# One transformer block on eight cores: the order of work in the passage from the attention to the feed-forward part

## The chip, the cores and the metric
The kernel runs on the 8 cores of one Trainium2 chip. Each core takes one of the 8 sequences of the batch (512 tokens of 512 values) and all the weights; the cores exchange nothing. The metric is the device time of the slowest core in microseconds (us).

## The reference
A block with modulated layer norms: an attention-like part (RWKV) and a feed-forward part with ternary weights. What matters here is what stands between the two and at the start of the second.

```python
mod = (_silu(L0_c) @ L0_wmod).reshape(L0_c.shape[0], 6, 1, -1)
sa, ca, ga, sb, cb, gb = (mod[:, 0], mod[:, 1], mod[:, 2], mod[:, 3], mod[:, 4], mod[:, 5])
# ga and gb are kept away from zero
h = _layernorm(x, axis=-1) * (1 + ca) + sa
x = x + ga * _L0_attn_ref(h, ...)          # ends in rwkv @ Wo.T
h = _layernorm(x, axis=-1) * (1 + cb) + sb
x = x + gb * _L0_ffn_ref(h, ...)
# _L0_ffn_ref: wq = ternary_quant(w) by groups of 64: scale = mean |w|, values -scale, 0, scale
#   gate, up = split(h @ wq_gu.T); hn = rms_norm(silu(gate) * up); return hn @ wq_p.T
```

## The kernel before
The program is written by hand, one instruction queue for each engine, and each queue runs in the order in which its block of the source is written. Semaphores join the queues. An engine that waits holds up all that stands behind in its queue.

**Tokens.** The 512 tokens are four tiles of 128 rows (t = 0 to 3), or two halves of 256 columns (n = 0, 1): half 0 is tiles 0 and 1. After the attention's last product (line 533) four banks hold the result by tokens, with channels along the row. For the feed-forward part the normalised rows have to be turned so that channels are on the partitions. The work for this is:
- VectorE: residual(t) adds the bank to xs (line 1169), stats_2(t) takes the row statistics (line 945), variance joins them for two tiles (lines 951, 953), row_shift(n) makes the shift of a half (line 1178).
- GpSimd: root(2) and root(3) give rstd for half 0 and half 1 (line 1314).
- ScalarE: normalize_half(n) writes the two normalised tiles of a half (line 847). It waits for row_shift(n).
- TensorE: rows_2(n) turns the two tiles of a half (line 545), 8 transposes into banks of their own for each half.
- ScalarE: columns_2 applies the modulation (line 840), four columns of 256 tokens for each half. It is run twice for each: once with a rounded result h2 (the high part, h2_hi_ready) and once in full precision, h2f. It waits for the modulation values CB[k], which VectorE makes (line 963), and for the transposes.
- VectorE: split_h2_lo(n) takes the difference of both as the low part (line 1185). h2f has room for one half, so the h2f columns of half 1 wait for the splits of half 0.
- TensorE: first_tiles(half, part) multiplies a half of the tokens with the first gate and up weights (line 574): part 0 is the high part of h2, part 1 the low part. The very first one also waits for the quantised weights of block 0 to be placed.

**Weights.** 24 blocks of 128x1024 are quantised in the kernel, while other work runs. For block q ScalarE makes the magnitudes (magnitude, line 712) and the signs (sign_of, line 722); TensorE averages them over groups of 64 (mean_of_groups(q, piece), two pieces for a block, line 476) into the one bank MEAN_BANK; ScalarE reads each piece out (take_mean, line 734). mean_of_groups of a piece waits until the piece before it was read. VectorE then runs, by units of one or two blocks, clamp_scale (989), rest (993), edge (997), value (1001), mask (1007) and signed (1012), or signed_in_place (1019) for units 0, 1 and the last, which writes the result straight into its place. Unit 0 is block 0, unit 1 block 1, unit 2 block 2, unit 3 blocks 3 and 4. clamp_scale(3) waits for all means of block 4. Where the weights aren't placed by VectorE, a transfer of GpSimd's queue widens them into place (widen, line 1326).

**The feed-forward loop.** For j = 0 to 15 TensorE makes the gate and the up tile (up_tile(2j) and up_tile(2j+1), line 558; both of j = 0 are the first_tiles) and the output's share of tile j - 2 (down_tile, line 582), with mean_of_groups of the coming blocks between them. ScalarE takes the SiLU of the gate (line 903), VectorE multiplies (line 1254, hid), ScalarE rounds it (line 874) and squares it (line 887), VectorE takes the low part (split_hid_lo, line 1227).

**Loads.** SyncE's queue loads raw block q (line 421) once the signs of the block that had its place are made. The load of block 12 waits for the signs of block 5.

Of the kernel before, what the change touches and what calls it, by code (L numbers as in the profile page):

```python
# [18 lines left out]
TT = T // P  # L19
# [90 lines left out]
def attn_ffn_block(nc, x, c_row, wmod_t, w_kvr, w_o, blocks, decay_in, first_in, out):  # L110
# [4 lines left out]
    with ExitStack() as ctx:  # L115
# [350 lines left out]
        def _(pe):  # L466
# [98 lines left out]
            def first_tiles(half, part):  # L565

                tokens = slice(half * HALF, (half + 1) * HALF)
                for k in range(KD):

                    pe.wait_ge((h2_hi_ready, h2_lo_ready)[part], half * KD + k + 1)  # L570
                    if half == 0 and part == 0 and k == 0:
                        wait_wq(pe, POSITION["gu", 0])
                    for g in range(2):
                        mm = nc.tensor.matmul(bank[UP_BANKS[g]][:, tokens], wq_gu[:, gu_place(0), k, g, :],
                                              h2[:, part, k, tokens], start=(part == 0 and k == 0),
                                              stop=(part == 1 and k == KD - 1))
                        if half == 1 and part == 1 and k == KD - 1:
                            mm.then_inc(up_filled, 1)
# [70 lines left out]

            pe.wait_ge(x2_ready, 2)  # L650
            first_tiles(0, 0)
            mean_of_groups(4, 1)
            first_tiles(0, 1)
            rows_2(1)
            mean_of_groups(5, 0)
            first_tiles(1, 0)
            first_tiles(1, 1)
# [48 lines left out]
        def _(act):  # L706
# [142 lines left out]

            take_mean(3, 0)  # L850
            take_mean(3, 1)
            for n in range(2):
                normalize_half(n)
                if n == 0:
                    take_mean(4, 0)
                else:
                    sign_of(5)
                for k in range(KD):
                    columns_2(n, k, half_of(h2[:, 0], k, n), h2_hi_ready)
                for k in range(KD):  # L860
                    if n > 0:

                        act.wait_ge(h2_lo_ready, k + 1)
                    columns_2(n, k, h2f[:, k, :], h2f_ready)
                if n == 0:
                    take_mean(4, 1)
# [27 lines left out]
            for j in range(NJ):  # L894
                pieces = [divmod(p, 2) for p in pieces_beside(j)]
                steps = list(beside(j, STEPS_BEFORE, 2 * N_BLOCKS))
                if j >= SPLIT_FIRST:
                    split_hid(j - 1)
                act.wait_ge(up_filled, 2 * j + 1)
                if j >= 2:  # L900

                    act.wait_ge(hid_ready, j - 1)
                nc.scalar.activation(sg[:, j % 2, :], bank[UP_BANKS[2 * j % 3]][:], ACT.Silu).then_inc(silu_ready, 1)  # L903
                if j == 0:
                    take_mean(ATTN_BLOCKS, 1)
                    take_mean(ATTN_BLOCKS + 1, 0)
                if j == GATE_BESIDE:
                    take_gate(1, gb_rows, MEAN_BANK)
                for q, piece in pieces[0:1] if j > 1 else ():
                    take_mean(q, piece)  # L910
                for u in steps[0:1]:
                    weight_step(u)
                if j == 0:
                    take_mean(ATTN_BLOCKS + 1, 1)
                for q, piece in pieces[1:2] if j != 1 else ():
                    take_mean(q, piece)
                if j == GATE_BESIDE - 1:
                    diagonals(1, GB)
                if 0 < j < SPLIT_FIRST:
                    split_hid(j - 1)  # L920
                if j > 0:
                    square(j - 1)
                for q, piece in pieces[2:3]:
                    take_mean(q, piece)
                for u in steps[1:2]:
                    weight_step(u)
                for q, piece in pieces[3:4]:
                    take_mean(q, piece)
                for u in steps[2:3]:
                    weight_step(u)  # L930
# [5 lines left out]
        def _(dve):  # L936
# [66 lines left out]
            def mask(n):  # L1003

                dve.wait_ge(mask_ready, n + 1)
                dve.wait_ge(value_ready, n + 1)
                nc.vector.tensor_tensor(abs_unit(n), abs_unit(n), mask_unit(n), ALU.mult).then_inc(masked, 1)  # L1007
# [186 lines left out]
            stats_2(0)  # L1194
            stats_2(1)
            variance(TT, TT + 2)
            mask(0)
            modulation(CB[0], 1.0)
            row_shift(0)
            modulation(CB[1], 1.0)  # L1200
            signed_in_place(0)
            value(1)
            modulation(CB[2], 1.0)
            mask(1)
            modulation(CB[3], 1.0)
            residual(2)
            residual(3)
            stats_2(2)
            stats_2(3)
            variance(TT + 2, 2 * TT)  # L1210
            split_h2_lo(0)
            row_shift(1)
            signed_in_place(1)
            clamp_scale(2)
            rest(2)
            clamp_scale(3)
            edge(2)
            value(2)
# [179 lines left out]
```

## Time and profile before

| | us |
|---|---|
| median of 2 runs | 195.28 |
| the runs | 194.93 and 195.63 |
| the profiled execution, its own time | 197.08 |
| its span on the slowest core | 195.3 |
| spans of the 8 cores | 192.2 to 195.3 |

| engine | busy us | share of the span |
|---|---|---|
| TensorE (PE) | 174.4 | 89% |
| VectorE (DVE) | 173.7 | 89% |
| ScalarE (ACT) | 132.9 | 68% |
| GpSimd (POOL) | 43.6 | 22% |

All times within an execution are counted from the start of the span of the slowest core. PE, DVE, ACT, POOL and SP in the rows are TensorE, VectorE, ScalarE, GpSimd and SyncE. A line such as L840 is that line of the kernel. An instruction's duration is often longer than the time from its start to the start of the next one on the same engine, since the next one is begun while the first drains; where a queue has no wait in it, the distance of starts is its rate.

### The profile page before, as it was taken

How to read it: one execution, taken by the hardware profiler on the slowest of the kernel's cores; microseconds unless marked ns; L12 is line 12 of the kernel's file. 1: busy time of each engine (PE TensorE's matmuls, PEld its weight loads, DVE VectorE, ACT ScalarE, POOL GpSimd, SP SyncE). 2: the span in 40 equal slices, each digit the busy share in tenths (PEclk: the TensorE clock that was granted, in tenths of full speed). 3: DMA queues.
4: the chain of work that ended last, by engine and by line, in shares of the span. 5: the costliest groups of instructions: out<-in, count | busy, mean ns of one | idle time of the engine just before them, and what ended most of it. 6: DMA issues, size and time to landing. Idle time of an engine off the chain costs nothing.

```text
span 195.3 us, 2422 instructions; the slowest of 8 cores (192.2 to 195.3 us)
## 1 busy us (share of the span) xinstructions
PE 174.4 (89%) x752; PEld 122.7 (63%) x752; DVE 173.7 (89%) x265; ACT 132.9 (68%) x208; POOL 43.6 (22%) x50
## 2 busy tenths in 40 slices
PE   0995899999999966999699999999999999999960
PEld 1691448777864414766367677777678667888840
DVE  2775789999989899999999999999999998999663
ACT  3426751896592456897999999999999898322400
POOL 1300006081713020101203133050404054040061
PEclk9999699999999996589969999999999999999998
DMA  5999999973308990033798397979535395654005
GB/s 140 246 281 355 323 352 346 267 269 117 108 1 202 300 341 16 0 107 112 257 311 289 123 356 268 326 258 287 185 84 198 74 279 147 168 179 93 0 0 215
DMA packets 13646, 38.96 MB, mean 199 GB/s; under 512 B 1601, under 2 KB 1601, under 8 KB 13506
## 3 DMA queue, kind: packets, MB, share of 16 engines
q1 hardware_dynamic: 9170, 25.18, 40.2%
q0 software_dynamic: 4464, 13.63, 24.1%
q8 instruction: 6, 0.10, 0.2%
q14 instruction: 6, 0.05, 0.1%
HBM read 24.12 MB, written 1.05 MB: 129 GB/s over the span
## 4 chain that ended last, share of the span: by engine, by line
PE 66%; ACT 10%; DVE 8%; DMA 6%; issue 4%; SPq 3%; POOL 1%; DVEq 0%; ACTq 0%
PE bank L558 25%; PE bank L582 12%; PE bank L527 10%; PE bank L533 6%; DMA wmod_sb<-in_wmod_t 6%; PE bank L495 5%; PE bank L476 5%; ACT q_scale L734 2%; ACT q_abs L712 2%; DVE wmod_sb L963 2%; DVE xn L1285 1%; DVE ln_st L945 1%; ACT q_sign_last L722 1%; PE bank L483 1%; DVE xs L1169 1%
## 5 line engine op out<-in xcount | busy, mean ns | idle before, releaser
L558 PE MATMUL bank<-h,wq_gu 128*128 128x512 f32 x240 | 62.3, 408 | 0.0
L558 PEld LDWEIGHTS bank<-h,wq_gu 128*128 128x128 f32 x240 | 45.2, 191 | 9.3 <-DMA wq_gu<-q_abs 0.2
L734 ACT ACTIVATE q_scale<-bank 128x512 bf16<-128x512 f32 x48 | 28.6, 597 | 14.5 <-PE bank L476 14.5
L582 PE MATMUL bank<-wq_proj,hid_s 128*128 128x512 f32 x128 | 36.7, 425 | 0.0
L582 PEld LDWEIGHTS bank<-wq_proj,hid_s 128*128 128x128 f32 x128 | 24.5, 192 | 4.2
L476 PE MATMUL bank<-q_abs,group_mean 128*128 128x512 bf16 x48 | 19.5, 406 | 3.2 <-ACT q_scale L734 2.8
L527 PE MATMUL bank<-h,kvr_hi 128*128 128x512 f32 x72 | 19.4, 405 | 0.0
L963 DVE CUSTOM_DVE_ANT_0 wmod_sb<-wmod_sb,c_silu 128x512 f32<-128x512 f32 x24 | 16.3, 696 | 3.3 <-DMA wmod_sb<-in_wmod_t 3.3
L1326 POOL DMA_DIRECT2D wq_gu<-q_abs x14 | 8.8, 634 | 45.0 <-DVE q_abs L1012 45.0
L1007 DVE TENSOR_TENSOR q_abs<-q_abs,q_mask 128x2048 bf16<-128x2048 bf16 (+1 forms) x14 | 15.0, 1068 | 0.6
L527 PEld LDWEIGHTS bank<-h,kvr_hi 128*128 128x128 f32 x72 | 13.5, 189 | 3.1 <-ACT kvr_hi L740 0.2
L476 PEld LDWEIGHTS bank<-q_abs,group_mean 128*128 128x128 bf16 x48 | 4.8, 100 | 16.7 <-issue 15.2
L495 PE MATMUL bank<-hf,kvr_raw 128*128 128x512 f32 x24 | 12.8, 674 | 2.6 <-ACT hf L758 2.6
L993 DVE TENSOR_TENSOR q_scale<-q_scale,q_abs 128x2048 bf16<-128x2048 bf16 (+1 forms) x14 | 14.9, 1068 | 0.2
L874 ACT ACTIVATE hid_s<-hid 128x512 fp32r<-128x512 f32 x16 | 10.1, 630 | 7.3 <-DVE hid L1254 7.3
L997 DVE TENSOR_TENSOR q_mask<-q_scale,q_abs 128x2048 bf16<-128x2048 bf16 (+1 forms) x14 | 14.9, 1066 | 0.1
L1001 DVE TENSOR_TENSOR q_abs<-q_abs,q_scale 128x2048 bf16<-128x2048 bf16 (+1 forms) x14 | 14.9, 1065 | 0.0
L712 ACT ACTIVATE q_abs<-raw 128x1024 bf16<-128x1024 f32 x14 | 14.7, 1051 | 0.0
L533 PE MATMUL bank<-wo_raw,rw 128*128 128x512 f32 x32 | 14.2, 592 | 0.0
L1320 POOL TENSOR_TENSOR kvr_lo<-kvr_raw,kvr_hi 128x1536 fp32r<-128x1536 f32 x2 | 7.9, 3927 | 26.7 <-ACT kvr_hi L740 19.2
L903 ACT ACTIVATE sg<-bank 128x512 f32<-128x512 f32 x16 | 9.6, 599 | 5.8 <-PE bank L558 5.3
L1109 DVE RECIPROCAL den<-den 128x512 f32<-128x512 f32 x4 | 13.3, 3337 | 0.0
(102 smaller groups left out, 283.4 us busy)
## 6 DMA issues: line engine op xcount, KB each, us to landing
raw<-in_blocks SPq DMA_DIRECT2D x14, 512.0 KB, 4.3
wq_gu<-q_abs POOLq DMA_DIRECT2D x14, 512.0 KB, 3.7
wmod_sb<-in_wmod_t SPq DMA_DIRECT2D x12, 512.0 KB, 9.9
raw_more<-in_blocks SPq DMA_DIRECT2D x10, 512.0 KB, 4.9
wq_proj<-q_abs POOLq DMA_DIRECT2D x7, 512.0 KB, 3.7
kvr_raw<-in_w_kvr SPq DMA_DIRECT2D x2, 768.0 KB, 15.0
ssq<-hid_sq POOLq DMA_DIRECT2D x5, 256.0 KB, 4.3
wv<-hid_sq POOLq DMA_DIRECT2D x5, 256.0 KB, 4.6
```

Source lines behind the costliest of these rows:

```text
L476: nc.tensor.matmul(bank[MEAN_BANK][:], group_mean[:], abs_block(q)[:, piece * PIECE:(piece + 1) * PIECE], start=True, stop=True).then_inc( ...
L495: mm = nc.tensor.matmul(bank[KVR_BANKS[0][w]][:], kvr_raw[:, 0, w, k, :], hf[:, k, :], start=k == 0, stop=k == KD - 1)
L527: mm = nc.tensor.matmul(into[:], (kvr_hi, kvr_lo)[wp][:, c, w, k, :], h[:, hp, k, :], start=first_one, stop=last_one)
L533: mm = nc.tensor.matmul(bank[Y_BANKS[t]][:], rw[:, c, t * P:(t + 1) * P], wo_raw[:, c, :], start=c == 0, stop=c == KD - 1)
L558: mm = nc.tensor.matmul(bank[UP_BANKS[n % 3]][:], wq_gu[:, gu_place(j), k, g, :], h2[:, part, k, :], start=(part == 0 and k == 0), stop=(p ...
L582: mm = nc.tensor.matmul(bank[t][:], hid_s[:, j % RING_HID, part, t * P:(t + 1) * P], wq_proj[:, j // 2 % RING_PROJ, j % 2, :], start=(j == ...
L712: nc.scalar.activation(abs_block(q), raw_block(q), ACT.Abs).then_inc(abs_ready, 1)
L734: nc.scalar.activation(q_scale[:, (q + 1) % RING_SCALE, piece * PIECE:(piece + 1) * PIECE], bank[MEAN_BANK][:], ACT.Copy).then_inc(mean_re ...
L963: nc.vector.tensor_tensor_reduce(w, w, c_silu[:], 1.0, start, ALU.mult, ALU.add, mod[:, n:n + 1]).then_inc(mod_done, 1)
L993: nc.vector.tensor_tensor(scale_unit(n), scale_unit(n), abs_unit(n), ALU.subtract).then_inc(rest_ready, 1)
L997: nc.vector.tensor_tensor(mask_unit(n), scale_unit(n), abs_unit(n), ALU.is_lt).then_inc(mask_ready, 1)
L1007: nc.vector.tensor_tensor(abs_unit(n), abs_unit(n), mask_unit(n), ALU.mult).then_inc(masked, 1)
```

## The change
Only orders are changed, in four places of three queues.
- TensorE: rows_2(1), the transposes of half 1, comes right behind the first product of half 0, ahead of mean_of_groups(4, 1) and first_tiles(0, 1).
- ScalarE: both halves are normalised first, with take_mean(4, 0) between; then come the columns of half 0, take_mean(4, 1), and the columns of half 1. 
- ScalarE: sign_of(5) moves from ahead of the columns of half 1 to behind the SiLU of j = 0.
- VectorE: residual(2), residual(3) and the statistics of tiles 2 and 3 come right behind those of tiles 0 and 1. signed_in_place(0) goes behind the modulation of CB[3], and split_h2_lo(0) goes behind rest(2).

```diff
@@ -649,9 +649,9 @@
 
             pe.wait_ge(x2_ready, 2)
             first_tiles(0, 0)
+            rows_2(1)
             mean_of_groups(4, 1)
             first_tiles(0, 1)
-            rows_2(1)
             mean_of_groups(5, 0)
             first_tiles(1, 0)
             first_tiles(1, 1)
@@ -849,12 +849,10 @@
 
             take_mean(3, 0)
             take_mean(3, 1)
+            normalize_half(0)
+            take_mean(4, 0)
+            normalize_half(1)
             for n in range(2):
-                normalize_half(n)
-                if n == 0:
-                    take_mean(4, 0)
-                else:
-                    sign_of(5)
                 for k in range(KD):
                     columns_2(n, k, half_of(h2[:, 0], k, n), h2_hi_ready)
                 for k in range(KD):
@@ -902,6 +900,7 @@
                     act.wait_ge(hid_ready, j - 1)
                 nc.scalar.activation(sg[:, j % 2, :], bank[UP_BANKS[2 * j % 3]][:], ACT.Silu).then_inc(silu_ready, 1)
                 if j == 0:
+                    sign_of(5)
                     take_mean(ATTN_BLOCKS, 1)
                     take_mean(ATTN_BLOCKS + 1, 0)
                 if j == GATE_BESIDE:
@@ -1194,25 +1193,25 @@
             stats_2(0)
             stats_2(1)
             variance(TT, TT + 2)
+            residual(2)
+            residual(3)
+            row_shift(0)
+            stats_2(2)
+            stats_2(3)
+            variance(TT + 2, 2 * TT)
             mask(0)
             modulation(CB[0], 1.0)
-            row_shift(0)
+            row_shift(1)
             modulation(CB[1], 1.0)
-            signed_in_place(0)
             value(1)
             modulation(CB[2], 1.0)
             mask(1)
             modulation(CB[3], 1.0)
-            residual(2)
-            residual(3)
-            stats_2(2)
-            stats_2(3)
-            variance(TT + 2, 2 * TT)
-            split_h2_lo(0)
-            row_shift(1)
+            signed_in_place(0)
             signed_in_place(1)
             clamp_scale(2)
             rest(2)
+            split_h2_lo(0)
             clamp_scale(3)
             edge(2)
             value(2)
```

## Rows read from the trace of the kernel before

**Rows 1.** The page: the span, and the chain that ended last by engine
```profile
span 195.3 us, 2422 instructions; the slowest of 8 cores (192.2 to 195.3 us)
...
PE 66%; ACT 10%; DVE 8%; DMA 6%; issue 4%; SPq 3%; POOL 1%; DVEq 0%; ACTq 0%
```
**Rows 2.** Stretch, length, busy PE, PEld, DVE, ACT, POOL; PEclk, DMA share, GB/s
```profile
80.00:84.40 4.40, 4.19 (x18) 3.56 (x18) 4.37 (x10) 3.87 (x7) 0.71 (x1) 0.50 0.00 0
...
88.50:95.40 6.90, 6.82 (x29) 4.53 (x27) 6.76 (x8) 6.34 (x10) 0.76 (x1) 1.00 0.54 160
95.40:97.10 1.70, 0.00 (x0) 0.00 (x0) 1.67 (x3) 1.70 (x5) 1.30 (x2) 1.00 0.75 275
97.10:102.00 4.90, 4.86 (x14) 3.30 (x14) 4.76 (x6) 4.68 (x7) 0.00 (x0) 0.65 1.00 334
102.00:152.00 50.00, 49.78 (x221) 36.63 (x220) 49.64 (x63) 48.09 (x76) 12.87 (x18) 1.00 0.76 238
```
**Rows 3.** Timeline of TensorE: start, duration, instruction, idle before and its releaser
```profile
77.17 2.11 PE L574 MATMUL bank<-h,wq_gu 128*128 128x256 f32 x8 [1.19 <-issue]
...
80.21 2.08 PE L574 MATMUL bank<-h,wq_gu 128*128 128x256 f32 x8 [0.48 <-DVE h L1185]
...
83.90 0.63 PE L476 MATMUL bank<-q_abs,group_mean 128*128 128x512 bf16 x1
...
93.25 2.13 PE L558 MATMUL bank<-h,wq_gu 128*128 128x512 f32 x8
97.14 0.38 PE L476 MATMUL bank<-q_abs,group_mean 128*128 128x512 bf16 x1 [1.76 <-ACT q_scale L734]
```
**Rows 4.** Timeline of ScalarE in the passage
```profile
76.02 0.60 ACT L734 ACTIVATE q_scale<-bank 128x512 bf16<-128x512 f32 x1 [1.63 <-PE bank L476]
76.51 1.92 ACT L840 ACTIVATE h<-bank,mod 128x256 fp32r<-128x256 f32 x4
...
81.27 1.52 ACT L847 ACTIVATE xn<-xs,shift,rstd 128x512 f32<-128x512 f32 x2 [0.53 <-DVE shift L1178]
82.70 1.04 ACT L722 ACTIVATE q_sign_last<-raw 128x1024 bf16<-128x1024 f32 x1
83.72 1.93 ACT L840 ACTIVATE h<-bank,mod 128x256 fp32r<-128x256 f32 x4
85.53 1.95 ACT L840 ACTIVATE h2f<-bank,mod 128x256 f32<-128x256 f32 x4
...
88.47 0.60 ACT L903 ACTIVATE sg<-bank 128x512 f32<-128x512 f32 x1 [0.52 <-PE bank L574]
...
90.11 0.60 ACT L734 ACTIVATE q_scale<-bank 128x512 bf16<-128x512 f32 x1 [0.56 <-PE bank L476]
```
**Rows 5.** Timeline of VectorE in the passage
```profile
71.39 0.69 DVE L1007 TENSOR_TENSOR q_abs<-q_abs,q_mask 128x1024 bf16<-128x1024 bf16 x1
72.00 0.68 DVE L963 CUSTOM_DVE_ANT_0 wmod_sb<-wmod_sb,c_silu 128x512 f32<-128x512 f32 x1
...
73.36 1.22 DVE L1019 TENSOR_TENSOR wq_gu<-q_abs,q_sign_first 128x1024 fp32r<-128x1024 bf16 x1
...
76.92 1.28 DVE L1169 TENSOR_TENSOR xs<-bank,xs 128x512 f32<-128x512 f32 x2
78.12 1.27 DVE L945 BATCH_NORM_STATS2 ln_st<-xs 128x6 f32<-128x512 f32 x2
...
79.73 1.43 DVE L1185 TENSOR_TENSOR h<-h2f,h 128x256 fp32r<-128x256 f32 x4
...
86.20 1.79 DVE L1185 TENSOR_TENSOR h<-h2f,h 128x256 fp32r<-128x256 f32 x4 [0.17 <-ACT h2f L840]
```
**Rows 6.** Timeline of GpSimd: the two roots of the passage
```profile
71.56 1.08 POOL L1314 TENSOR_TENSOR rstd<-ln_ve,minus_half 128x2 f32<-128x2 f32 x1 [11.34 <-DVE ln_ve L953]
79.90 0.81 POOL L1314 TENSOR_TENSOR rstd<-ln_ve,minus_half 128x2 f32<-128x2 f32 x1 [7.26 <-DVE ln_ve L953]
```
**Rows 7.** The page: transfers, size and median us from issue to landing
```profile
wq_gu<-q_abs POOLq DMA_DIRECT2D x14, 512.0 KB, 3.7
```

## The prediction
> **What bounds the kernel now.** I read the totals and the chain that ended last first [rows 1]: TensorE carries 66% of the chain, ScalarE 10%, VectorE 8%. Then the busy time by stretch [rows 2]: from 102 to 152 us TensorE is busy 49.78 of 50 us and VectorE 49.64 of 50, both full. What can move the end is therefore the passage from the attention to the feed-forward part, 71 to 102 us, and there three things are to be seen. First, TensorE's granted clock is 0.50 of its 2.4 GHz (its lower level, 1.2 GHz) from 80 to 84.4 us. Second, TensorE stands from 95.4 to 97.1 us with no work at all, while ScalarE is busy for all of that stretch, and the clock then falls again, to a mean of 0.65 over 97.1 to 102. Third, the row at 97.14 of TensorE's timeline [rows 3] names what it waited for: mean_of_groups(7, 1) waits 1.76 us for ScalarE's take_mean(7, 0). So in the middle of the passage the setter is ScalarE's queue, which [rows 4] show. The rows from 88.5 to 102 us [rows 2] show it busy 6.34 of 6.90, 1.70 of 1.70 and 4.68 of 4.90 us.
>
> **What stays.** The change adds and removes no instruction, transfer or byte. Every cost is a delay. Up to 71.39 us nothing differs. residual(2) and residual(3) take 76.92 to 78.12, 1.20 us for the pair [rows 5]; put at 71.39 they end at 72.59, before root(2) on GpSimd gives rstd at 71.56 + 1.08 = 72.64 [rows 6]. row_shift(0), the first normalisation and rows_2(0) therefore stay where they are, and take_mean(4, 0) stays at 76.02 [rows 4].
>
> **VectorE up to the first placed block.** row_shift(0) follows rstd, so take 72.75 for what is behind it: both stats_2 1.20 and the variance take 1.61 together (78.12 to 79.73 [rows 5]), so 74.36. Then come seven instructions of one size, mask(0), modulation(CB[0]), modulation(CB[1]), value(1), modulation(CB[2]), mask(1) and modulation(CB[3]), and row_shift(1) among them. I take 0.61 for each of the seven, the step from the row at 71.39 to that at 72.00, and an estimated 0.1 for row_shift(1): 7 x 0.61 + 0.1 = 4.4 us, giving 78.8. signed_in_place(0) is now behind all of them: 78.8 + 1.22 = 80.0. Before it ended at 73.36 + 1.22 = 74.58. This matters because first_tiles(0, 0) waits for that placed block. In the kernel before the block was there 2.6 us before the product began at 77.17 [rows 3]; now the block is what TensorE waits for, and first_tiles(0, 0) begins at about 80.1 us, 2.9 us later.
>
> row_shift(1) at about 75.7 is ready before ScalarE wants it at 76.51, so normalize_half(1) goes 76.51 to 77.94 (1.43 us, from 81.27 to 82.70 [rows 4]), columns_2 of half 0 from 77.94 to 79.8, its h2f columns to about 81.6. The modulation CB[3] is ready at 78.8, its column is the fourth, at 79.35. None of these four waits.
>
> **The new wait on ScalarE.** take_mean(4, 1) stands in ScalarE's queue before all columns of half 1. It needs mean_of_groups(4, 1), which TensorE now issues behind rows_2(1), so behind first_tiles(0, 0) too. In the kernel before first_tiles(0, 1) and the transposes took 80.21 to 83.90, 3.69 us at the lower clock [rows 3]; the new pair, first_tiles(0, 0) and the same transposes, has the same instructions, so mean_of_groups(4, 1) starts at 80.1 + 3.7 = 83.8 and ends 0.63 later (the row at 83.90). ScalarE stands from 81.6 to about 84.4, with all eight columns of half 1 queued behind it. Two things follow.
> - ScalarE: take_mean(4, 1) 84.45, columns at 84.94 (0.49 later, as 76.02 to 76.51), h2f columns at 86.75 (1.81 later, as 83.72 to 85.53). Before these began at 85.53. Delay: **1.2 us**. The sign of block 5, 0.95 to 1.02 us of ScalarE (82.70 to 83.72), was before them and is gone, which is in this sum.
> - VectorE waits in clamp_scale(3) for the same take_mean(4, 1), from about 83.4 to 85.0, with edge(2), value(2), mask(2) and split_h2_lo(1) behind. They are done by 87.6; split_h2_lo(1) is limited by the h2f columns as it was at 86.20, so it and all of VectorE behind it, hid(0) and rest(3) among it, are late by the same 1.2 us.
>
> first_tiles(1, 1) follows these splits, and the SiLU of tile 0 starts at 88.47 + 1.2 = 89.7.
>
> **The sign that comes later.** sign_of(5) now sits between this SiLU and take_mean(5, 1). At its old place it stood in front of the columns; at the new one it stands in a queue in which ScalarE has only one larger gap, 0.56 us before the row at 90.11. That gap is no cover: take_mean(6, 0) waits there for mean_of_groups(6, 0), and that one for take_mean(5, 1), which the sign delays. So the sign costs its step of **0.95 us**, down to take_mean(7, 0) and TensorE's stall: the product stream restarts at 97.14 + 1.2 + 0.95 = 99.3 instead of 97.14. Nothing to take is left between: TensorE's work of 88.5 to 95.4 comes 1.2 us later and has a wait of some 0.7 us for the delayed take_mean(5, 1) in it, so it ends about 97.3, and a stall of 1.8 to 2 us stays. sign_of(5) also gates the load of block 12 on SyncE, first needed over 15 us later. The widening transfer of block 2 follows signed(2), right behind the split of 86.20; split 1.79, signed 0.6 and 3.7 to landing [rows 5, 7] give 92.3, now 93.5; its reader, up_tile(4), began at 93.25 and now begins past 95. Hidden. If that cover were gone, each microsecond of lateness past 95 would cost TensorE nothing until the stall of 1.8 us is used up.
>
> **Sum.** +1.2 (late mean, with the removed sign in it) + 0.95 (sign) = +2.2 us. Behind 99.3 all of TensorE's work follows without a gap, so no slack gives it back; VectorE is 1.2 us late by its own chain and never later than the engines that it waits for, so it is not the new bound. The profiled execution's own time is 197.1 us, its span 195.3 [rows 1]; it would take 199.3 with a span of 197.5. The median of the runs shown is 195.28, 1.8 below that execution's own time and equal to its span; on it I set 195.28 + 2.2 = **197.5 us**, 1.1% more. About 2% is what a measurement of this kernel can tell from no change.
>
> **Clock, a bound.** The trace of before can't tell the clock of the new order. At the lower level the product of up_tile(5), the first part of TensorE's stream from 97.14 on, and what follows lose half their speed: 4.9 us at a mean of 0.65 is 1.7 us of lost work [rows 2]. If the clock did not fall there, the sum is 2.2 - 1.7 = +0.5; if another stretch as long were at the lower level on the path, +3.9. I take the same fall as before, since TensorE is again without work for 1.8 us just before, plus the 0.7 us near 91, where mean_of_groups(6, 0) waits for the delayed mean. The rise at about 84.4 should stay: TensorE runs unbroken from 80.1, before from 80.21.
> By the Trainium skill (TensorE: Matmul & The Clock Gate, section "What you observe" and the one behind it) the throttled state is the default, activity releases it, and the moment moves between runs. By that rule the trace agrees on the order (a rise after unbroken work, a fall after a stall), and the rule alone would let the sum fall anywhere between the two ends given before.
>
> **Rivals.**
> - A, the clock is late or lost once more, the case on the slower side. For it: TensorE is now empty from 76.0 to 80.1, and during the first_tiles of half 1 it again only follows the columns. Against it: from 80.1 to 87 it is as full as before. Place: up_tile(2) and up_tile(3), 88.5 to 95.4. Price 1.7: 2.2 + 1.7 = 3.9, 199.2 us. It decides from 1.7 us on, where it passes 2%; before that it is hidden in TensorE's stall.
> - B, the clock does not fall after the second stall, because the stall is shorter: +0.5, 195.8 us. Against it: the stall keeps its length by the sum.
> - C, not slower: ScalarE's gaps of 0.5 to 0.6 us before the rows at 88.47 and 90.11 swallow the sign (1.2 us left), and the stall then being near 0.8 us, the clock stays up: 1.2 - 1.7 = -0.5, 194.8 us. For it: the gaps are there. Against: both are waits for TensorE that move along.
> - D, root(3) on GpSimd and mask(0) on VectorE exclude each other. root(3) now starts at 74.6 beside mask(0); at worst it starts only when the mask is over, so rstd is there at 75.0 + 1.08 = 76.1 instead of 75.7 at the latest, row_shift(1) holds VectorE 0.4 us, the placed block and all behind it come 0.4 us later: +2.6, 197.9 us. Rows against it: root(3) took 0.81 us beside split_h2_lo(0) and root(2) 1.08 beside mask(0) [rows 5, 6], so the most that the overlap is seen to cost is 0.3. By the Trainium skill (SBUF — State Buffer, "Summary: rules for kernel authors") of a VectorE operation with two SBUF inputs and a GpSimd operation reading SBUF the second to issue blocks fully until the first is done; the trace doesn't agree, since at 79.90 the GpSimd operation ran inside a run of such VectorE operations.
> - E, the change does what its words say: all columns without a pause, half 1 earlier. It would need mean_of_groups(4, 1) early; by the order on TensorE it isn't, so this has no share of its own beside C.
>
> **Numbers.** Forecast (+1.5 to +3.0, 196.8 to 198.3) 0.56; D 0.08; A 0.14; B 0.12; C 0.10. Range 195.4 to 199.3: it holds the forecast, D, B and nearly all of A, and leaves out C. Faster by over 2% (under 191.4) 0.02; slower by over 2% (over 199.2) 0.11, the worse part of A with a little beside; within 2% 0.87.
>
> **What would show it.** First_tiles(0, 0) starts near 80.1 and is released by the placed block of line 1019; ScalarE has a gap of 2 to 3 us before take_mean(4, 1) at 84.4; VectorE has one of 1.6 us before clamp_scale(3); the first h2f column of half 1 starts near 86.75 and the first SiLU near 89.7; take_mean(5, 1) follows the sign; TensorE restarts near 99.3. The prediction is wrong if the restart is before 98 or the clock's fall behind it is missing, or if TensorE waits for the placed block beyond 81.

## The result and the profile after

The changed kernel took 198.08 us (median of 11 runs) against 195.79 us for the kernel before (median of 10): ratio 1.0108, 95% interval 1.0068 to 1.0147. On 195.8 that is 2.1 us more. The forecast was 2.2 more, inside 2%. In some executions of either kernel the cores of one die run at a lower clock and the time is longer; all ratios and typical cores below are taken from the other executions alone.

The profiled execution took 198.56 us with a span of 196.8 on its slowest core, core 3 (before 197.08 and 195.3 on core 7). Cores reach the passage at different times: residual(1), which lies ahead of the changed part, begins at 67.50 us there and at 69.18 in the rows of before. So I give most times below as distances from the start of residual(1).

The page's span, chain and one of its groups, of the kernel after:
```profile
span 196.8 us, 2422 instructions; the slowest of 8 cores (193.7 to 196.8 us)
...
PE 63%; DVE 13%; DMA 9%; ACT 6%; issue 3%; SPq 3%; POOL 1%; DVEq 0%; ACTq 0%; POOLq 0%
...
L582 PE MATMUL bank<-wq_proj,hid_s 128*128 128x512 f32 x128 | 36.1, 421 | 1.9 <-DMA wq_proj<-q_abs 1.9
```
Against [rows 1] VectorE and DMA have taken shares of the chain from TensorE and ScalarE. The last row is new on the slowest core: TensorE waited 1.9 us for a transfer of quantised weights, which the prediction did not have. The kernel before has this wait too, on core 4 (2.31 us), which the prediction did not look at.

Busy time by stretch, kernel after, same columns as [rows 2]:
```profile
80.00:84.40 4.40, 4.40 (x23) 4.18 (x23) 2.95 (x7) 1.83 (x4) 0.00 (x0) 0.57 0.00 0
...
88.50:95.40 6.90, 5.88 (x26) 4.00 (x24) 6.38 (x7) 6.34 (x9) 0.82 (x2) 1.00 0.71 221
...
97.10:102.00 4.90, 2.75 (x10) 1.61 (x10) 4.76 (x6) 4.90 (x9) 0.00 (x0) 1.00 1.06 359
102.00:152.00 50.00, 49.21 (x217) 36.16 (x218) 48.53 (x63) 46.63 (x74) 12.38 (x18) 1.00 0.80 237
```
From 80 to 84.4 us VectorE and ScalarE, before busy for 4.37 and 3.87 us, stand idle for 1.5 and 2.6 us. From 97.1 to 102 the granted clock is at its upper level on this core (1.00 against 0.65), and TensorE is still only busy 2.75 of 4.9 us: it waits.

VectorE in the passage, kernel after:
```profile
69.72 1.28 DVE L1168 TENSOR_TENSOR xs<-bank,xs 128x512 f32<-128x512 f32 x2
...
72.59 0.69 DVE L1006 TENSOR_TENSOR q_abs<-q_abs,q_mask 128x1024 bf16<-128x1024 bf16 x1
...
76.99 2.36 DVE L1018 TENSOR_TENSOR wq_gu<-q_abs,q_sign_first 128x1024 fp32r<-128x1024 bf16 x2
...
83.20 0.69 DVE L988 TENSOR_SCALAR q_scale<-q_scale 128x2048 bf16<-128x2048 bf16 x1 [1.45 <-ACT q_scale L734]
...
85.81 1.54 DVE L1184 TENSOR_TENSOR h<-h2f,h 128x256 fp32r<-128x256 f32 x4
```
ScalarE:
```profile
77.17 0.56 ACT L840 ACTIVATE h<-bank,mod 128x256 fp32r<-128x256 f32 x1 [0.22 <-DVE mod L962]
77.64 1.93 ACT L840 ACTIVATE h2f<-bank,mod 128x256 f32<-128x256 f32 x4
82.57 0.60 ACT L734 ACTIVATE q_scale<-bank 128x512 bf16<-128x512 f32 x1 [3.01 <-PE bank L476]
83.07 1.93 ACT L840 ACTIVATE h<-bank,mod 128x256 fp32r<-128x256 f32 x4
84.87 1.96 ACT L840 ACTIVATE h2f<-bank,mod 128x256 f32<-128x256 f32 x4
...
87.83 0.60 ACT L901 ACTIVATE sg<-bank 128x512 f32<-128x512 f32 x1 [0.52 <-PE bank L574]
88.33 1.05 ACT L722 ACTIVATE q_sign_last<-raw 128x1024 bf16<-128x1024 f32 x1
89.27 0.59 ACT L734 ACTIVATE q_scale<-bank 128x512 bf16<-128x512 f32 x1
90.42 0.60 ACT L734 ACTIVATE q_scale<-bank 128x512 bf16<-128x512 f32 x1 [0.56 <-PE bank L476]
```
TensorE:
```profile
78.36 2.04 PE L574 MATMUL bank<-h,wq_gu 128*128 128x256 f32 x8 [4.81 <-DVE wq_gu L1018]
...
80.20 1.91 PE L545 MATMUL bank<-ident,xn 128*128 128x128 f32 x8
...
81.90 0.63 PE L476 MATMUL bank<-q_abs,group_mean 128*128 128x512 bf16 x1
...
90.01 0.38 PE L476 MATMUL bank<-q_abs,group_mean 128*128 128x512 bf16 x1 [0.94 <-ACT q_scale L734]
...
97.44 0.38 PE L476 MATMUL bank<-q_abs,group_mean 128*128 128x512 bf16 x1 [1.76 <-ACT q_scale L734]
...
102.56 1.20 PE L582 MATMUL bank<-wq_proj,hid_s 128*128 128x512 f32 x4 [1.88 <-DMA wq_proj<-q_abs]
```
The chain can be read off. The first product waits for the placed block (4.81 us idle, released by line 1018) and starts 10.86 us after residual(1) instead of 7.99. The transposes and the mean follow; ScalarE stands 3.01 us before take_mean(4, 1), VectorE 1.45 us before clamp_scale(3). The first h2f column of half 1 starts at 17.37 instead of 16.35, the first SiLU at 20.33 instead of 19.29: **+1.0 us**. The sign follows (88.33), and TensorE's stream restarts, with mean_of_groups(7, 1), at 29.94 instead of 27.96: **+2.0 us**. The stall ahead of it has kept its 1.76 us [rows 3]. Over the 8 cores of each profile these two points agree within 0.04 us.

The last row is the part that varies. The widening of proj block 0 (the first block of the output's weights), which the first down_tile needs, was issued at 27.6 us and took 7.4 us to land:
```profile
DMA to landing us min/median/max: 7.4/7.4/7.4
```
Over the cores it took 5.2 to 7.4 us, before 3.6 to 6.0. Right ahead of it SyncE issues three loads, those of blocks 12, 13 and 14. Kernel before (core 7), then kernel after (core 3):
```profile
83.76 10.63 SPq L421 DMA_DIRECT2D raw<-in_blocks  x3
95.75 0.76 POOL L1326 DMA_DIRECT2D wq_proj<-q_abs  x1 [6.07 <-DVE q_abs L1012]
```
```profile
89.40 5.29 SPq L421 DMA_DIRECT2D raw<-in_blocks  x3
95.11 0.56 POOL L1325 DMA_DIRECT2D wq_proj<-q_abs  x1 [6.08 <-DVE q_abs L1011]
```
Before, the three are spread over 10.63 us, and the first is out 12 us ahead of the widening. After, all three are issued within 5.29 us, and the first is out 5.7 us ahead of it.

The way from residual(1) to the end of the span, taken core by core, shows what each part costs:

| from residual(1) to the end, us | before | after |
|---|---|---|
| clock up behind the stall, no transfer wait over 0.4 us | 126.1 to 126.3 (cores 0, 1, 3) | 127.8 to 127.9 (cores 0, 1, 6) |
| clock fallen behind the stall, no transfer wait | 126.1 to 126.5 (cores 2, 5, 6, 7) | 128.4 and 128.6 (cores 7, 4) |
| clock fallen, and a transfer wait of 0.5 us later | - | 129.2 (core 5) |
| wait of 1.9 to 2.3 us for proj block 0 | 128.6 (core 4, clock fallen behind this wait) | 128.8 and 129.3 (cores 2, 3) |

So the change costs 1.7 us on a core that meets neither a fall of the clock nor a transfer wait, and about 2.3 us where the clock falls. A core's span is this way and the time at which it reaches residual(1), 66.1 to 69.2 us in the profile before and 65.8 to 67.5 after. That the two slowest spans differ by only 1.5 us is chance: core 7 of the profile before was the slowest because it arrived last.

**How the runs are compared.** A kernel's time is that of its slowest core, and any core can meet this transfer wait or come late to the passage, so the time scatters by 1 to 2 us between executions. I therefore also give the typical core: the median of the 8 spans of an execution, and the median of that over the executions. For the kernel before it was 193.0 to 193.1 in three sets of executions on different chips. Landing is the time from the issue of the widening of proj block 0 to its landing, and the next column counts the cores whose first down_tile waited over 0.15 us for it.

| kernel | first SiLU | restart | landing, proj 0 | cores that waited for it | typical core | ratio to before (95%) |
|---|---|---|---|---|---|---|
| before | 19.3 | 28.0 | 3.6 to 6.0 | 2 | 193.0 | 1 |
| after | 20.3 | 29.9 | 5.2 to 7.4 | 2 | 194.95 | 1.0108 (1.0068 to 1.0147) |
| e1_sign_in_gap | 20.0 to 20.3 | 28.7 to 29.0 | 4.1 to 6.2 | 4 | 194.25 | 1.0107 (1.0048 to 1.0165) |
| e11_gap_again (as e1) | 20.2 to 20.3 | 28.9 to 29.0 | 3.3 to 5.4 | 2 | 194.1 | 1.0056 (1.0021 to 1.0091) |
| e2_mean_ahead | 19.0 | 28.6 | 5.1 to 7.1 | 4 | 193.75 | 1.0116 (1.0069 to 1.0164) |
| e3_both_ahead | 18.7 | 28.3 | 5.5 to 7.6 | 5 | 193.20 | 1.0070 (1.0037 to 1.0103) |
| e4_both_and_sign | 18.7 | 27.3 | 3.5 to 5.2 | 1 | 192.25 | 0.9978 (0.9937 to 1.0018) |
| e10_again (as e4) | 18.7 | 27.3 | 3.9 to 5.7 | 2 | 192.25 | 0.9939 (0.9904 to 0.9974) |
| e5_sign_alone | 19.3 | 28.9 | 5.3 to 7.2 | 5 | 193.8 | 1.0085 (1.0039 to 1.0131) |
| e6_loads_late | 18.7 | 28.3 | 3.4 to 3.6 | 0 | 195.4 | 1.0162 (1.0111 to 1.0214) |
| e7_hold_clock | 20.1 to 20.3 | filled | 4.8 to 7.0 | 4 | 195.0 | 1.0124 (1.0033 to 1.0215) |
| e8_vector_alone | 21.0 to 21.5 | 29.6 to 30.1 | 3.9 to 4.9 | 1 | 194.80 | 1.0119 (1.0054 to 1.0185) |
| e9_split_ahead | 18.1 to 18.6 | 26.8 to 27.3 | 3.1 to 5.2 | 5 | 193.35 | 1.0001 (0.9966 to 1.0036) |

First SiLU and restart are us after residual(1), in the profiled execution; the typical core is in us. All ratios lie within the 2% that count as the same time, except that the intervals of e6 and e7 reach past 1.02 and leave it open for these two.

### The profile page after: what moved, and what is told of

It reads as the page before. It is cut to its first block, busy times and chain, and to the rows that moved or that the text cites. A ratio compares the mean times of both kernels' runs of the same rounds, so it can differ in the third digit from the quotient of the medians.

```text
span 196.8 us, 2422 instructions; the slowest of 8 cores (193.7 to 196.8 us)
## 1 busy us (share of the span) xinstructions
PE 170.7 (87%) x752; PEld 122.0 (62%) x752; DVE 173.8 (88%) x265; ACT 132.7 (67%) x208; POOL 42.9 (22%) x50
## 4 chain that ended last, share of the span: by engine, by line
PE 63%; DVE 13%; DMA 9%; ACT 6%; issue 3%; SPq 3%; POOL 1%; DVEq 0%; ACTq 0%; POOLq 0%
PE bank L558 23%; PE bank L582 12%; PE bank L527 10%; PE bank L533 6%; DMA wmod_sb<-in_wmod_t 5%; PE bank L476 4%; PE bank L495 4%; DMA wq_proj<-q_abs 4%; ACT q_scale L734 2%; DVE wmod_sb L962 2%; DVE q_abs L1006 1%; DVE xn L1284 1%; DVE ln_st L944 1%; DVE q_abs L1000 1%; PE bank L483 1%
## 5 line engine op out<-in xcount | busy, mean ns | idle before, releaser
L558 PE MATMUL bank<-h,wq_gu 128*128 128x512 f32 x240 | 61.3, 402 | 0.0
L558 PEld LDWEIGHTS bank<-h,wq_gu 128*128 128x128 f32 x240 | 44.7, 188 | 9.1 <-issue 0.2
L734 ACT ACTIVATE q_scale<-bank 128x512 bf16<-128x512 f32 x48 | 28.6, 596 | 18.1 <-PE bank L476 18.1
L582 PE MATMUL bank<-wq_proj,hid_s 128*128 128x512 f32 x128 | 36.1, 421 | 1.9 <-DMA wq_proj<-q_abs 1.9
L582 PEld LDWEIGHTS bank<-wq_proj,hid_s 128*128 128x128 f32 x128 | 24.0, 189 | 6.2 <-DMA wq_proj<-q_abs 2.2
L476 PE MATMUL bank<-q_abs,group_mean 128*128 128x512 bf16 x48 | 18.7, 389 | 4.7 <-ACT q_scale L734 4.2
L1253 DVE TENSOR_TENSOR hid<-bank,sg 128x512 f32<-128x512 f32 x16 | 11.0, 686 | 2.4 <-PE bank L558 2.0
```

The source lines that it names most:

```text
L476: nc.tensor.matmul(bank[MEAN_BANK][:], group_mean[:], abs_block(q)[:, piece * PIECE:(piece + 1) * PIECE], start=True, stop=True).then_inc( ...
L558: mm = nc.tensor.matmul(bank[UP_BANKS[n % 3]][:], wq_gu[:, gu_place(j), k, g, :], h2[:, part, k, :], start=(part == 0 and k == 0), stop=(p ...
L582: mm = nc.tensor.matmul(bank[t][:], hid_s[:, j % RING_HID, part, t * P:(t + 1) * P], wq_proj[:, j // 2 % RING_PROJ, j % 2, :], start=(j == ...
L734: nc.scalar.activation(q_scale[:, (q + 1) % RING_SCALE, piece * PIECE:(piece + 1) * PIECE], bank[MEAN_BANK][:], ACT.Copy).then_inc(mean_re ...
```

## The experiments

The theory: the new place of signed_in_place(0) delays the first product, rows_2(1) and mean_of_groups(4, 1) are queued behind it, ScalarE is late with half 1 (+1.0), and the moved sign costs its whole step (+0.95). The rivals: gaps swallow the sign; the placed block sets all; the clock's second fall is what costs.

**The sign into ScalarE's gap.**
```diff
 for n in range(2):
     ...
     if n == 0:
+        sign_of(5)
         take_mean(4, 1)
 ...
 if j == 0:
-    sign_of(5)
     take_mean(ATTN_BLOCKS, 1)
```


> The changed kernel with sign_of(5) ahead of take_mean(4, 1), where ScalarE stands 3.0 us, instead of behind the first SiLU. Theory (the moved sign costs its whole step of 0.95 us on ScalarE's chain, since the gap before take_mean(6, 0) moves along): 0.95 us less than the changed kernel, about 1.1 us over the kernel before; the first SiLU stays 20.3 us after residual(1) begins, TensorE's stream restarts 29.0 us after it instead of 29.9. Rival (the gaps of 0.5 us around the SiLU swallow the sign): no difference to the changed kernel, restart at 29.9.


The restart went from 29.94 to 29.0 and the first SiLU stayed, as the theory has it (on two cores both came 0.3 us earlier still). ScalarE of core 5 shows why nothing else moved:
```profile
78.41 1.07 ACT L722 ACTIVATE q_sign_last<-raw 128x1024 bf16<-128x1024 f32 x1
81.55 0.60 ACT L734 ACTIVATE q_scale<-bank 128x512 bf16<-128x512 f32 x1 [2.07 <-PE bank L476]
...
88.45 0.60 ACT L734 ACTIVATE q_scale<-bank 128x512 bf16<-128x512 f32 x1 [0.56 <-PE bank L476]
```
The sign lies in the gap, which shrinks from 3.0 to 2.07 us; the gap of 0.56 before take_mean(6, 0) is there with the sign and without it. The rival is out. The typical core was 0.7 us shorter, but the time of six executions was no less, so I ran the same kernel again:

> e1_sign_in_gap once more: the changed kernel with the sign in ScalarE's gap. Its restart was 0.96 us earlier than in the changed kernel and its typical core 0.65 us shorter, but its time was no less. Theory (six executions were too few for the slowest of eight cores, of which each has a chance to wait for the widening): ratio 1.004 to 1.008. Rival (the place costs something that I have not seen): ratio 1.010 or more again.


Now the ratio is 1.0056, within the theory's range. The intervals of the two sets overlap, so they don't contradict each other; that six executions were too few for the slowest of eight cores fits this and is not shown by it.

**What ScalarE needs, ahead of the blocked product.**
```diff
 pe.wait_ge(x2_ready, 2)
+mean_of_groups(4, 1)
 first_tiles(0, 0)
 rows_2(1)
-mean_of_groups(4, 1)
```


> The changed kernel with mean_of_groups(4, 1) ahead of first_tiles(0, 0), the transposes of half 1 still behind it. Theory (ScalarE's late start on half 1 comes from what stands on TensorE behind the wait for the placed block): take_mean(4, 1) no longer waits, but the columns of half 1 now wait for the transposes, at 14.4 us after residual(1) begins instead of 15.6; 1.1 us less than the changed kernel. If only the mean were late: columns at 12.5, up to 2 us less. Rival (VectorE sets the first SiLU): less than 0.3 us.


```diff
 pe.wait_ge(x2_ready, 2)
+rows_2(1)
+mean_of_groups(4, 1)
 first_tiles(0, 0)
-rows_2(1)
-mean_of_groups(4, 1)
```


> The changed kernel with rows_2(1) and mean_of_groups(4, 1) both ahead of first_tiles(0, 0), so that nothing which ScalarE needs is queued behind the wait for the placed block. Theory: ScalarE has no gap before half 1, its columns begin at 12.5 us after residual(1) instead of 15.6, and VectorE's mask(2) and split_h2_lo(1) become what the first SiLU waits for: SiLU at 18.5 instead of 20.3, 1.8 us less than the changed kernel. Rival (ScalarE alone sets it): SiLU at 17.3, 3.0 us less. Rival (the wait for the placed block sets it): no gain.


With the mean ahead the first SiLU came 1.35 us earlier, with both 1.7; the typical core was 1.2 and 1.75 us shorter than in the changed kernel. In both the first product still began at 10.86. So the placed block alone is not the cost: it is what stands behind the product that waits for it. In the second kernel (core 3) ScalarE has no gap before half 1 and waits at the SiLU instead, behind VectorE, whose queue has no gap at all:
```profile
78.89 0.64 ACT L734 ACTIVATE q_scale<-bank 128x512 bf16<-128x512 f32 x1
79.36 1.99 ACT L840 ACTIVATE h<-bank,mod 128x256 fp32r<-128x256 f32 x4
81.17 2.02 ACT L840 ACTIVATE h2f<-bank,mod 128x256 f32<-128x256 f32 x4
...
85.15 0.60 ACT L901 ACTIVATE sg<-bank 128x512 f32<-128x512 f32 x1 [1.47 <-PE bank L574]
```
```profile
82.64 0.69 DVE L1006 TENSOR_TENSOR q_abs<-q_abs,q_mask 128x1024 bf16<-128x1024 bf16 x1
83.25 1.42 DVE L1184 TENSOR_TENSOR h<-h2f,h 128x256 fp32r<-128x256 f32 x4
```
But the time hardly followed: 1.0116 for the first, 1.0070 for the second. The restart is at 28.6 and 28.3, close to the 28.0 of the kernel before, and yet both are slower than it. The table shows what is left: the landing of proj block 0, 5.1 to 7.6 us, with 4 and 5 of 8 cores waiting for it. In the second kernel cores 1 and 3, which waited 0.3 us and not at all, reach the end 126.2 us after residual(1), as in the kernel before; cores 0 and 2, which waited 3.1 and 1.1 us, reach it after 129.4 and 128.5.

**Both ahead, and the sign as well.** The edits of e3 and e1 together.

> As the one before (both ahead of first_tiles(0, 0)), and sign_of(5) ahead of take_mean(4, 1). There is no gap there any more, but by the theory VectorE has the longer way to the first SiLU, by about 1 us, so the sign is hidden: 0.95 us less than the kernel without the move of the sign, 2.7 less than the changed kernel, 0.6 less than the kernel before. Rival (ScalarE sets the first SiLU there): the sign costs there what it saves later, and the two kernels are equal.


Restart at 27.3, the same first SiLU: the sign is free there. The landing fell to 3.5 to 5.2 us with it. The typical core is 2.7 us below the changed kernel and 0.8 below the kernel before. The interval of this run took in 1, so it was run again:

> e4_both_and_sign once more, to see on another set of executions whether it is faster than the kernel before. Theory: restart at 27.3 instead of 28.0 and no bunch of loads: 0.6 to 0.8 us less than the kernel before on the typical core, ratio 0.996 to 0.997. Rival (the transfer tail eats the gain): ratio 1.000.


0.9939 (0.9904 to 0.9974), and the typical core is the same. This order is faster than the changed kernel by some 1.5%; against the kernel before it is 0.2 and 0.6% faster in the two sets, of which the second alone leaves out 1, with a typical core 0.8 us shorter in both.

**The sign alone, on the kernel before.**
```diff
-                else:
-                    sign_of(5)
 ...
                 if j == 0:
+                    sign_of(5)
                     take_mean(ATTN_BLOCKS, 1)
```


> The kernel before with sign_of(5) alone moved behind the first SiLU; all orders else as before. Times from the start of residual(1). Theory (the sign leaves a place where VectorE covers half of it and comes to one where nothing covers it): SiLU of tile 0 at 18.8 instead of 19.3, restart of TensorE's stream at 28.4 instead of 28.0; and, since the load of block 12 then stands right before those of 13 and 14, the widening of proj block 0 lands in 5 us or more instead of 3.6 to 6.0, and more cores wait for it: 0.4 to 1.5 us more than the kernel before. Rival (the bunch of loads is harmless): 0.4 us, and no more waits for that transfer than before. Rival (the sign is free at either place): no change.


One size was missed: the first SiLU did not come earlier (19.3). With the sign gone ScalarE itself waits there, for the transposes of half 1 (core 1, where residual(1) begins at 66.81 us):
```profile
81.34 1.94 ACT L840 ACTIVATE h<-bank,mod 128x256 fp32r<-128x256 f32 x4 [0.93 <-PE bank L545]
```
The columns start at 14.53 us as in the kernel before (14.54), so at its old place the sign was covered in full. At the new one it costs its full 0.95 at the restart (28.9), and 0.8 on the typical core. The bunch of loads is confirmed: SyncE issues the loads of blocks 12, 13 and 14 at 20.9, 23.5 and 25.8 us, widening follows at 26.6 and lands 5.3 to 7.2 us later, and 5 of 8 cores wait up to 1.7 us. In the kernel before the load of block 12 was out at 14.6. On the slowest core (core 1), who waited longest between 95 and 105 us:
```profile
ACT q_scale L734 <- PE bank L476: 2.3, 1, 2.3
DVE q_scale L988 <- ACT q_scale L734: 2.0, 1, 2.0
...
PE bank L582 <- DMA wq_proj<-q_abs: 1.7, 1, 1.7
```
The transfer stops TensorE, and through the next mean also ScalarE and VectorE. This one edit gives 1.0085 (1.0039 to 1.0131). By the restart and the typical core it is just under half of what the whole change costs (0.95 of 2.0 us and 0.8 of 1.9); the ratio lies nearer to the whole with 5 cores waiting instead of 2, and the two intervals overlap.

**The loads moved behind the widening**, on e3_both_ahead.
```diff
-sp.wait_ge(sign_ready, before + 1)
+sp.wait_ge(sign_ready, max(before + 1, 9) if q >= 12 else before + 1)
```


> The kernel e3_both_ahead with one edit on SyncE: the loads of blocks 12 to 14 wait for the signs of block 8, so they come behind the start of the widening of proj block 0 instead of in a bunch before it. Theory (that bunch delays the widening, and TensorE's first down_tile waits for it): the landing falls from 5.5 to 7.6 us to about 4 on every core, the waits of 0.2 to 3.1 us in front of down_tile(0) are gone, restart stays at 28.3, and the time is 1 us or more below e3_both_ahead, about that of the kernel before. Rival (the widening is slow by itself or by other transfers): landing and time unchanged.


The cause of the long landing is confirmed, the gain is not. Landing, core 2:
```profile
DMA to landing us min/median/max: 3.6/3.6/3.6
```
It is 3.4 to 3.6 on every core, none waits at the first down_tile, and TensorE goes on at once (98.19, 0.12 us behind the mean):
```profile
98.07 0.38 PE L476 MATMUL bank<-q_abs,group_mean 128*128 128x512 bf16 x1 [0.65 <-ACT q_scale L734]
98.19 1.17 PE L582 MATMUL bank<-wq_proj,hid_s 128*128 128x512 f32 x4
```
But the loads now run into the next widenings. On 5 of 8 cores TensorE waits 0.7 to 4.3 us at about 42 to 46 us after residual(1); core 1, between 105 and 115 us:
```profile
PE bank L558 <- DMA wq_gu<-q_abs: 4.3, 1, 4.3
```
The profiled execution was the longest of the six (202.13 us against 198.85 to 199.44), so 4.3 us is an extreme. The loads of blocks 12 to 16 are now issued within 3 us, and the widening that follows them took 7.1 to 11.5 us to land instead of 3.4 to 4.8 in e3. So the ratio rose to 1.0162. My expectation of 1 us less was wrong; what the run tells is that bunched loads lengthen whichever widening they meet.

**Is it the clock?** On 3 of 8 cores of the profile after, the clock fell behind the stall of 1.76 us, on 5 it stayed up (the expectation below says 4 and 4: core 2 was late for another reason, the transfer wait, and its clock was 1.00). The stretch from 98 to 100 us of cores 5 and 6, columns as in [rows 2]:
```profile
98.00:100.00 2.00, 2.00 (x6) 1.57 (x5) 1.90 (x3) 2.00 (x4) 0.00 (x0) 0.50 1.21 414
98.00:100.00 2.00, 1.50 (x8) 0.94 (x7) 1.90 (x3) 2.00 (x4) 0.00 (x0) 1.00 1.19 406
```
In the profile before the clock fell behind the same stall on cores 2, 5, 6 and 7. The test fills the stall:
```diff
+if j == 2:
+    hold_clock(28, 2)
 for q, piece in pieces[sooner:sooner + 1] if sooner >= 0 else ():
     mean_of_groups(q, piece)
```


> The changed kernel with 28 small products of TensorE (128 columns each, about 1.6 us, into a bank that is free there) in the stall of 1.76 us ahead of mean_of_groups(7, 1). Nothing is computed from them. On 4 of 8 cores the clock fell behind this stall, on 4 it stayed up. Theory (ScalarE's chain lies behind the slow products, so the fall costs little): the clock stays up on all cores, the SiLU of tile 6 starts at 38.0 on cores without a transfer wait instead of 38.7, 0.3 to 0.7 us less on the cores concerned and at most 0.3% in time. Rival (as predicted, 1.7 us for a fall): 1.7 us less on the cores concerned.


Core 5, TensorE, and the stretch after the stall (columns as in [rows 2]):
```profile
94.73 1.74 PE L601 MATMUL bank<-group_mean 128*128 128x128 bf16 x28
96.66 0.38 PE L476 MATMUL bank<-q_abs,group_mean 128*128 128x512 bf16 x1 [0.18 <-ACT q_scale L736]
```
```profile
94.00:99.00 5.00, 4.71 (x41) 3.48 (x40) 4.82 (x6) 5.00 (x9) 1.24 (x2) 1.00 0.93 318
```
The clock was 1.00 from 94 to 99 us on all 8 cores. On the two cores that met no transfer wait (0 and 5) the SiLU of tile 6 starts at 37.8 and 38.0 and the end comes 127.6 and 127.8 us after residual(1), as on the cores of the changed kernel whose clock stayed up, so the fall is taken away as expected. In the time nothing shows: 1.0124 (1.0033 to 1.0215, from three executions), and the typical core, 195.0, is that of the changed kernel. Other cores had a transfer wait, at proj block 0 or of 0.2 to 1.1 us near 110 us after residual(1).

The rival of 1.7 us is out, and the cores of one profile show it best. On cores without a transfer wait the SiLU of tile 6 starts at 36.1 with the clock up and at 36.4 (36.5 on core 2) with it fallen in the kernel before, and at 38.0 or 38.7 in the changed one: 0.3 and 0.7 us. By the end of the span the fall cost nothing in the kernel before and 0.5 to 0.8 us in the changed one (table above). ScalarE lies between: with fast products TensorE waits 0.65 us for it at the next mean.

**VectorE's order alone, on the kernel before.** The VectorE part of the diff only.

> The kernel before with VectorE's order alone changed. Theory: first_tiles(0, 0) waits for the placed block until 10.9 us after residual(1) begins; mean_of_groups(4, 1), first_tiles(0, 1) and the transposes of half 1 come behind it, and half 1 is normalised only behind take_mean(4, 1); the SiLU of tile 0 starts at about 22.6 instead of 19.3, the restart at 31.3, 3.3 us more than the kernel before: the other two parts of the change are what bring it back to 1.0. Rival (the placed block costs nothing since columns were late anyway): as the kernel before.


The first product began at 10.9 as expected, the first SiLU at 21.0 to 21.5, not 22.6, the restart at 29.6 to 30.1, 1.6 to 2.2 us late instead of 3.3. The size was off in two places: on core 5 first_tiles(0, 1) followed the mean without a wait, and the transposes of half 1 took 1.13 us where I had counted them at the lower clock (1.97 us in the kernel before). The typical core was 1.8 us longer than that of the kernel before. So VectorE's part does the harm. The new orders of TensorE and ScalarE bring the first SiLU back from about 21.2 to 20.3, and the sign that moves with them spends this again: the restart is 29.6 to 30.1 without them and 29.94 with them. Their orders without VectorE's were not run.

**One more step from the faster order.** On e4, split_h2_lo(1) ahead of value(2) and mask(2).
```diff
 edge(2)
+split_h2_lo(1)
 value(2)
 mask(2)
-split_h2_lo(1)
 signed(2)
```


> The kernel e4_both_and_sign with split_h2_lo(1) on VectorE ahead of value(2) and mask(2). In that kernel VectorE, not ScalarE, releases the last first_tiles. Theory: the first SiLU at 18.1 us after residual(1) instead of 18.7, restart at 26.8 instead of 27.3; VectorE's later work keeps its place, proj block 0 is issued for widening no earlier, so more cores wait for its transfer: typical core 0 to 0.5 us less, time of the slowest unchanged within 0.3%. Rival (ScalarE sets the first SiLU): no change in either.


The first SiLU came 0.5 us earlier on most cores (18.1, on two 18.5 and 18.6) and the restart too, at 26.8. But the typical core is 1.1 us longer than with e4 and the ratio is 1.0001. The widening of proj block 0 is now issued at 26.9 instead of 26.0, and that of block 2 at 20.1 instead of 19.1: every core waits for one of the two, or for the next, 0.6 to 2.2 us at the longest. The expectation had the later issue right and its price far too small.

## Why the prediction was right, and where not

The forecast (197.5, +2.2) stands beside 198.1 and a ratio that means +2.1. By its own steps:

- **The placed block.** Predicted 80.1 - 69.18 = 10.9 us after residual(1), measured 10.86. Right, on all cores.
- **The gaps.** ScalarE 3.01 us (predicted 2.8), VectorE 1.45 (1.6). Right. One small wait was excluded and came: 0.22 us of the fourth column for CB[3], inside the gap.
- **The late mean.** Predicted +1.2, measured +1.0 at the h2f columns and at the first SiLU. The product and the transposes took 3.54 us (78.36 to 81.90), not 3.7.
- **The sign.** Predicted +0.95 with no cover, measured 1.98 - 1.04 = 0.94; e1 takes it back, e5 gives it alone. Right.
- **Nothing given back.** The restart is 2.0 us later and the typical core 1.9 us longer, but on cores with the clock up and no transfer wait the end is only 1.7 us later, so about 0.3 us is given back there. Right but for that. e3 and e4 also show that VectorE becomes the bound once ScalarE is 1.7 us earlier.
- **The transfers: the step that failed.** "Hidden" was argued for the widening of block 2 and the late load of block 12, and those two are hidden (block 2 lands in 3.1 to 3.3 us, with no wait). But I asked only who needs the load of block 12, not what it meets. It joins the loads of 13 and 14 right before the widening of proj block 0, whose landing grows from 3.6 to 6.0 to 5.2 to 7.4 us and which on the profiled core held TensorE 1.88 us and on core 2 1.97. e4 against e3 and e6 against e3 show this. In the changed kernel the first down_tile is due some 2 us later and the widening is issued only 1 us later, so the transfer has a microsecond more and the wait comes only on some cores. That the sum came out at 2.1 is in part luck: this missing term is small there, and the next one was wrong as well.
- **The clock: a term of the wrong size.** I took the same fall as before. On the profiled core and four others there was none, on three there was, so one of the signs named for a wrong prediction is there on five cores. It did not break the forecast only because a fall is worth far less than the 1.7 us, which was lost speed counted as if TensorE alone were the chain. Measured: 0.3 and 0.7 us at the SiLU of tile 6, and 0 and 0.5 to 0.8 us at the end, before and after. So the change costs 1.7 us with the clock up and 2.3 with it fallen, on both sides of the forecast. Rivals A, B and C rest on 1.7 and fall with it. A clock lost once more didn't occur: from 17 us after residual(1) to the end of the products no core of the profile after has another stretch at the lower level.
- **The other sign.** The restart is at 97.44 us, ahead of the 98 that was named, but this core reached residual(1) 1.68 us earlier than core 7 of the profile before. Counted from there it is 29.94 us, where 98 means 28.8 and the forecast of 99.3 means 30.1.
- **Rival D.** root(3) took 1.08 us beside mask(0), root(2) 0.69 this time beside the residuals (72.76 and 69.89 us). VectorE's row_shift(1) came at 73.88, right when its queue reached it, so nothing came 0.4 us later. By the Trainium skill (SBUF — State Buffer, "Summary: rules for kernel authors") the second to issue would wait for the first in full; in the trace root(3) took 0.39 us longer than root(2), against the 0.5 us that were left of mask(0), and no engine waited for it. The 0.1 us between these two figures is too little to decide, so "the trace doesn't agree" in the prediction is stronger than its rows.
```profile
69.89 0.69 POOL L1313 TENSOR_TENSOR rstd<-ln_ve,minus_half 128x2 f32<-128x2 f32 x1 [11.34 <-DVE ln_ve L952]
72.76 1.08 POOL L1313 TENSOR_TENSOR rstd<-ln_ve,minus_half 128x2 f32<-128x2 f32 x1 [2.18 <-DVE ln_ve L952]
```

## What to carry to other kernels

When an instruction with a late operand is moved, list what is queued behind the one that waits for it: here the wait of the first product was harmless, and the transposes and the mean behind it cost 1.7 us. A gap on an engine is cover only if it doesn't wait for the very work that is delayed; the gap of 0.56 us moved along, the gap of 3.0 us took the sign for nothing. If a moved instruction frees a buffer, follow the load that it releases to the transfers that it will meet. Look at every core of a profile, not only the slowest, and compare kernels by the typical core as well.

## What the runs showed of the hardware that I had not expected

- A 512 KB widening transfer from SBUF to SBUF landed in 3.4 to 3.6 us on all 8 cores with the loads out of its way, and in 5.5 to 7.6 us in the same kernel with three 512 KB loads of another queue issued in the 6 us ahead of it.
- After the same stall of 1.76 us the granted clock fell on some cores and stayed up on others of the same execution: it fell on 4 of 8 in the profile before and on 3 of 8 in the profile after. The same fall cost nothing by the end in the one kernel and 0.5 to 0.8 us in the other.
- The cores of one execution differ by when they reach the passage (66.1 to 69.2 us before) by transfer waits and by falls of the clock, and by little else: counted from residual(1), the first SiLU and the restart agree within 0.04 us over the 8 cores of each of the two profiles, while the landing of proj block 0 spreads over 2.2 to 2.4 us.
